# A three-layer feature-crossing tower: the embedding rows kept in DRAM by field, one store a unit, and a new order around them

**Profiler page.** One profiled execution on the slowest core, in us unless ns is written; L12 is line 12 of the kernel. 1 busy time (PEld: TensorE's weight loads), 2 busy tenths in 40 slices (PEclk: granted clock), 3 DMA queues, 4 the chain that ended last, 5 costly groups with the idle time before them and its releaser, 6 DMA issues.

```text
span 208.1 us, 4516 instructions
## 1 busy us (share of the span) xinstructions
PE 179.2 (86%) x1790; PEld 121.4 (58%) x1790; DVE 146.1 (70%) x107; ACT 79.8 (38%) x277; POOL 101.4 (49%) x100
## 2 busy tenths in 40 slices
PE   0094939966989598999999999999999998899995
PEld 0082838763646374657676676766667675556541
DVE  1004680894979895979999999998999979610213
ACT  3000333463271526263617545364454545620310
POOL 3777777787878787887878777500000000000000
PEclk9999696999999999999999999999999999999999
DMA  4375767658589494968869699599679300000000
GB/s 109 79 171 133 229 166 179 157 146 213 166 224 257 94 256 88 274 141 220 232 134 274 143 245 242 122 251 260 143 196 283 102 3 0 0 3 0 0 0 0
DMA packets 30630, 30.88 MB, mean 148 GB/s; under 512 B 16817, under 2 KB 24113, under 8 KB 30610
## 3 DMA queue, kind: packets, MB, share of 16 engines
q1 hardware_dynamic: 14674, 28.25, 49.5%
q10 hardware_dynamic: 12864, 1.55, 5.5%
q0 software_dynamic: 3072, 0.79, 4.0%
HBM read 29.01 MB, written 1.57 MB: 147 GB/s over the span
## 4 chain that ended last, share of the span: by engine, by line
PE 42%; POOL 24%; DMA 15%; issue 8%; DVE 4%; ACT 3%; SPq 2%; ACTq 2%; DVEq 0%
POOL emb L205 24%; PE x_ps L327 19%; DMA x_rows<-emb 8%; DMA ax<-x_rows 4%; PE ps L361 4%; PE x_ps L303 4%; PE x_ps L431 3%; DVE z L233 3%; PE ring L315 3%; PE x_ps L414 3%; PE ring L368 2%; ACT bd L491 2%; DMA emb<-table,idx_sb 2%; PE ring L425 2%; PE ps L347 1%
## 5 line engine op out<-in xcount | busy, mean ns | idle before, releaser
L233 DVE TENSOR_TENSOR z<-ring,ax 128x2048 f32<-128x2048 f32 (+1 forms) x54 | 108.2, 2046 | 19.6 <-PE ring L315 19.6
L205 POOL DMA_INDIRECT emb<-table,idx_sb x96 | 101.2, 1054 | 31.7 <-issue 29.0
L327 PE MATMUL x_ps<-z,w_sb 128*64 128x256 f32 (+1 forms) x864 | 96.6, 368 | 14.1 <-ACT x_sb L446 10.3
L327 PEld LDWEIGHTS x_ps<-z,w_sb 128*64 128x64 f32 x864 | 60.9, 142 | 40.6 <-ACT x_sb L446 15.3
L219 DVE TENSOR_TENSOR z<-ax,rx 128x1536 f32<-128x1536 f32 (+1 forms) x18 | 28.5, 1582 | 15.8 <-DMA rx<-x_rows 11.8
L491 ACT ACTIVATE bd<-ps,mask_sb 128x96 f32<-128x96 f32 (+1 forms) x144 | 35.4, 438 | 0.3 <-PE ps L338 0.2
L446 ACT ACTIVATE x_sb<-x_ps 128x256 f32<-128x256 f32 (+1 forms) x36 | 13.3, 369 | 54.0 <-PE x_ps L303 36.7
L303 PE MATMUL x_ps<-z,w_sb 128*64 128x256 f32 (+1 forms) x216 | 24.3, 361 | 0.4 <-DVE z L219 0.4
L315 PE MATMUL ring<-x_sb,sel_sb 32*128 32x256 f32 (+1 forms) x288 | 18.9, 377 | 1.7 <-ACT x_sb L446 0.9
L303 PEld LDWEIGHTS x_ps<-z,w_sb 128*64 128x64 f32 x216 | 15.3, 141 | 6.8 <-DVE z L219 1.0
L446 ACT ACTIVATE g_sb<-ps 128x416 f32<-128x416 f32 (+1 forms) x18 | 8.6, 479 | 26.1 <-PE ps L361 24.9
(11 more groups left out here) (31 smaller groups left out, 44.1 us busy)
## 6 DMA issues: line engine op xcount, KB each, us to landing
ax<-x_rows SPq DMA_DIRECT2D x23, 384.0 KB
rx<-x_rows SPq DMA_DIRECT2D x23, 384.0 KB
rx<-x_rows SPq DMA_DIRECT2D x18, 192.0 KB
ax<-x_rows SPq DMA_DIRECT2D x18, 192.0 KB
emb<-table,idx_sb POOLq DMA_INDIRECT x96, 2.5
w_sb<-w SPq DMA_DIRECT2D x2, 384.0 KB, 5.0
x_rows<-emb ACTq DMA_DIRECT2D x14, 48.0 KB, 3.6
x0c<-x_rows SPq DMA_DIRECT2D x14, 48.0 KB
```

Source lines behind the costliest of these rows:

```text
L205: nc.gpsimd.indirect_dma_start(out=emb[:, g, :], out_offset=None, in_=table[:, :], in_offset=bass.IndirectOffsetOnAxis(ap=idx_sb[:, g:g + ...
L233: nc.vector.tensor_tensor(z2[:, u % 2, i, 0:J * n * D].rearrange("p (j s n) -> p j s n", j=J, s=2), right[:, :, :, 0:n // 2 * D], left, AL ...
L327: mm = nc.tensor.matmul(x2_ps[s * H:(s + 1) * H, 0:ns], w1_sb[:, i, j], z2[:, u % 2, i, at], start=(i == 0 and j == 0), stop=(i == I - 1 a ...
```

**Timings so far.**

| | us |
|---|---|
| median of 3 runs | 211.18 (210.45 to 211.61) |
| the profiled execution | 209.91 |
| its span in the profile | 208.1 |
| TensorE matmul busy | 179.2 (86%) |
| VectorE busy | 146.1 (70%) |
| GpSimd busy | 101.4 (49%) |
| ScalarE busy | 79.8 (38%) |
| mean DMA rate | 148 GB/s |

**Computes.**

```python
Xk = X0                                   # (512, 24, 16)
for W in (W0, W1, W2):                    # each to 64 outputs
    Wr = W.reshape(24, Xk.shape[1], 64)
    Xk = einsum('bfd,bhd,fho->bod', X0, Xk, Wr)
    outs.append(Xk.sum(axis=2))
z = concatenate(outs, axis=1)
h = relu(concatenate([z, dense_ctx], axis=1) @ W_top1 + b_top1)
y = relu(h @ W_top2 + b_top2) @ W_top3
```

**Patch.** X0 is kept in DRAM as 24 rows, one a field, instead of 16 rows of three fields side by side, of which eight were rotated copies. A unit has one store instead of three, all on ScalarE's queue. `rx` is loaded by four transfers and `ax` by three, each of one field group. X0 for the outer sums is loaded straight into the order of the transpose, so ScalarE's sorting copies go. Stores stand at other places in ScalarE's program, the outer sums and X0's transpose at the head of a unit in TensorE's, `bd` is built earlier in ScalarE's, and layer 1 runs two units ahead from unit 5.

```diff
-SWITCH = 7
+SWITCH = 5
-START_STORES = {0: 3, 1: 4, 6: 9, 7: 10, 8: 11}
-MID_STORES = {4: 7, 5: 8, 8: 12, 9: 13, 10: 14, 11: 15, 12: 16, 13: 17}
-END_STORES = {2: 5, 3: 6}
-PIECES = [1] + [2] * 3 + [4] * 3 + [2] * 11
+EARLY_STORES = {3: 5, 4: 6, 5: 7, 6: 8}
+LATE_STORES = {0: 3, 1: 4, 6: 9, 7: 10, 8: 11, 9: 12, 10: 13, 11: 14, 12: 15, 13: 16, 14: 17}
...
-            if 0 in parts:
-                eng.dma_start(dst[0], src).then_inc(stored[u], 16)
-            if 1 in parts:
-                eng.dma_start(dst[1][:, :, 0:2 * D], src[:, :, D:3 * D]).then_inc(stored_again[u], 16)
-                eng.dma_start(dst[1][:, :, 2 * D:3 * D], src[:, :, 0:D]).then_inc(stored_again[u], 16)
+            src = emb[:, first:first + I * nb].rearrange("p (i b) d -> p i (b d)", i=I)
+            dst = x0_rows[u][0:F * n * D].rearrange("(i p x) -> p i x", i=I, x=nb * D)
+            eng.dma_start(dst, src).then_inc(stored[u], 16)
...
+                by_v(0, 0, V)
+                by_v(1, 0, V)
+                by_v(2, 0, U)
+                by_v(2, U, V)
+                if u >= AXB:
+                    sp.wait_ge(z2_done, products(u - AXB, I - 1))
+                for i in range(I):
+                    by_u(i)
...
+                sp.dma_start(x0i[0:k, u % X0B], rows.rearrange("f (q n) -> (f q) n", n=GB * D))\
+                    .then_inc(x0i_in[u % X0B], 16)
...
             for u in range(UNITS):
                 if u >= 1:
                     main2(u - 1, 2)
+                if u >= 2:
+                    outer_sums(u - 2)
+                x0_by_column(u)
                 if SWITCH < u < LAST:
                     main1(u + 1)
                 main2(u, 0)
-                if u >= 2:
-                    outer_sums(u - 2, u)
-                if u == LAST:
+                if u >= 1:
                     x2_by_column(u - 1)
-                    x0_by_column(u)
                 main2(u, 1)
                 if u <= SWITCH:
                     main1(u + 1)
                 if u < LAST:
-                    if u >= 1:
-                        x2_by_column(u - 1)
-                    x0_by_column(u)
                     replicate(u + 1)
...
             for u in range(UNITS):
-                if u in START_STORES:
-                    store(act, START_STORES[u])
                 if u >= 1:
                     x2_copy(u - 1)
+                if u >= 2:
+                    g_copy(u - 2)
+                if u in EARLY_STORES:
+                    store(act, EARLY_STORES[u])
                 if SWITCH < u < LAST:
                     x1_copy(u + 1)
-                x0_sort(u)
-                if u >= 2:
-                    g_copy(u - 2)
-                if u in MID_STORES:
-                    store(act, MID_STORES[u])
+                bd_build(u)
+                if u >= 1:
+                    x2t_copy(u - 1)
+                if u in LATE_STORES:
+                    store(act, LATE_STORES[u])
                 if u <= SWITCH:
                     x1_copy(u + 1)
-                if u in END_STORES:
-                    store(act, END_STORES[u])
-                if u >= 1:
-                    x2t_copy(u - 1)
-                bd_build(u)
```

More of the change, by code:

```diff
@@ L26 @@
 ROW = UB * I * D
+BO = 16
+BY_V, BY_U = I + 1, I
 COLS = B * F // 128
-AXB, RXB, XCB = 4, 3, 6
+AXB, RXB, X0B = 4, 3, 4
 GB = 8
@@ L44, in products, with landed @@
         return I * u + i + 1
-    def landed(u, buffers):
-        return 16 * sum(PIECES[w] for w in range(u % buffers, u + 1, buffers))
+    def landed(u, buffers, transfers):
+        return 16 * transfers * (u // buffers + 1)
     with ExitStack() as ctx:
@@ L79, in dlrm_tower @@
         rx = sb("rx", [128, RXB, ROW])
-        x0c = sb("x0c", [U * 4, XCB, GB, I, D])
-        x0i = sb("x0i", [I * 32, GB, D])
+        x0i = sb("x0i", [F * UB // GB, X0B, GB * D])
         z1 = sb("z1", [128, 2, I, NU])
@@ L106, in dlrm_tower @@
         stored = [sem("stored_%d" % u) for u in range(UNITS)]
-        stored_again = [sem("stored_again_%d" % u) for u in range(UNITS)]
         ax_in = [sem("ax_in_%d" % b) for b in range(AXB)]
         rx_in = [sem("rx_in_%d" % b) for b in range(RXB)]
-        x0c_in = [sem("x0c_in_%d" % b) for b in range(XCB)]
+        x0i_in = [sem("x0i_in_%d" % b) for b in range(X0B)]
         w0_ready = sem("w0_ready")
@@ L113, in dlrm_tower @@
         rep_done, z2_done, l2_done, x2_copied = sem("rep_done"), sem("z2_done"), sem("l2_done"), sem("x2_copied")
-        x0i_zeroed, x0_sorted, x0_turned, x2_turned, x2t_copied, bd_done = (
-            sem("x0i_zeroed"), sem("x0_sorted"), sem("x0_turned"), sem("x2_turned"), sem("x2t_copied"), sem("bd_done"))
+        x0_turned, x2_turned, x2t_copied, bd_done = (
+            sem("x0_turned"), sem("x2_turned"), sem("x2t_copied"), sem("bd_done"))
         g_done, g_copied = sem("g_done"), sem("g_copied")
@@ L125, in rows_of, with store @@
         def rows_of(u):
-            m = SIZES[u] * I * D
-            return x0_rows[u][0:V * m].rearrange("(v m) -> v m", m=m)
-        def store(eng, u, parts=(0, 1)):
+            m = SIZES[u] * D
+            return x0_rows[u][0:F * m].rearrange("(f m) -> f m", m=m)
+        def store(eng, u):
             n = SIZES[u]
-            eng.wait_ge(gathered[u], 16 * I * n // 16)
+            nb = n // BO
+            eng.wait_ge(gathered[u], 16 * I * nb)
             first = STARTS[u] * F // 128
-            src = emb[:, first:first + I * n // 16].rearrange("p (h i) d -> p h (i d)", i=I)
-            dst = rows_of(u).rearrange("(c h a) (b n) -> c (a b) h n", c=2, h=n // 16, b=n)
-            if 0 in parts:
-                eng.dma_start(dst[0], src).then_inc(stored[u], 16)
-            if 1 in parts:
-                eng.dma_start(dst[1][:, :, 0:2 * D], src[:, :, D:3 * D]).then_inc(stored_again[u], 16)
-                eng.dma_start(dst[1][:, :, 2 * D:3 * D], src[:, :, 0:D]).then_inc(stored_again[u], 16)
+            src = emb[:, first:first + I * nb].rearrange("p (i b) d -> p i (b d)", i=I)
+            dst = x0_rows[u][0:F * n * D].rearrange("(i p x) -> p i x", i=I, x=nb * D)
+            eng.dma_start(dst, src).then_inc(stored[u], 16)
         @block.sync
@@ L144, in load @@
             def load(u):
-                m = SIZES[u] * I * D
+                m = SIZES[u] * D
                 rows = rows_of(u)
[L148 to L178, removed]
+                def by_v(i, first, end):
+                    row = 8 * i + first if 8 * i + first < F else 0
+                    src = rows[row:row + end - first].rearrange("v (a n) -> v a n", a=1)
+                    sp.dma_start(rx[first * U:end * U, u % RXB, i * m:(i + 1) * m],
+                                 src.to_broadcast([end - first, U, m])).then_inc(rx_in[u % RXB], 16)
@@ new lines, in by_u @@
+                def by_u(i):
+                    src = rows[i * U:(i + 1) * U].rearrange("(a u) n -> a u n", a=1)
+                    sp.dma_start(ax[:, u % AXB, i * m:(i + 1) * m],
+                                 src.to_broadcast([V, U, m])).then_inc(ax_in[u % AXB], 16)
+                sp.wait_ge(stored[u], 16)
+                if u >= RXB:
+                    sp.wait_ge(z1_done, u - RXB + 1)
+                by_v(0, 0, V)
+                by_v(1, 0, V)
+                by_v(2, 0, U)
+                by_v(2, U, V)
@@ L180, in _ @@
+                if u >= AXB:
+                    sp.wait_ge(z2_done, products(u - AXB, I - 1))
+                for i in range(I):
+                    by_u(i)
+                if u >= X0B:
+                    sp.wait_ge(x0_turned, u - X0B + 1)
+                k = F * SIZES[u] // GB
+                sp.dma_start(x0i[0:k, u % X0B], rows.rearrange("f (q n) -> (f q) n", n=GB * D))\
+                    .then_inc(x0i_in[u % X0B], 16)
             sp.dma_start(ids_sb[:], ids).then_inc(ids_in, 16)
@@ L186, in _ @@
             sp.dma_start(w1_sb[:], w1).then_inc(w1_in, 16)
-            store(sp, 0, parts=(1,))
             for u in range(UNITS):
@@ L214, in layer1 @@
                 m = n * I * D
-                dve.wait_ge(rx_in[u % RXB], landed(u, RXB))
-                dve.wait_ge(ax_in[u % AXB], landed(u, AXB))
+                dve.wait_ge(rx_in[u % RXB], landed(u, RXB, BY_V))
+                dve.wait_ge(ax_in[u % AXB], landed(u, AXB, BY_U))
                 if u >= 2:
                     dve.wait_ge(l1_done, u - 1)
-                nc.vector.tensor_tensor(z1[:, u % 2, :, 0:n * D].rearrange("p i (b d) -> p i b d", d=D),
-                                        ax[:, u % AXB, 0:m].rearrange("p (b i d) -> p i b d", i=I, d=D),
-                                        rx[:, u % RXB, 0:m].rearrange("p (b i d) -> p i b d", i=I, d=D),
+                nc.vector.tensor_tensor(z1[:, u % 2, :, 0:n * D],
+                                        ax[:, u % AXB, 0:m].rearrange("p (i x) -> p i x", i=I),
+                                        rx[:, u % RXB, 0:m].rearrange("p (i x) -> p i x", i=I),
```

(45 more changed lines are left out.)

**After the run.** The kernel now needs 8.7% more time.

The changed kernel takes 229.88 us (median of 4 runs, 227.56 to 231.31) against 210.81 us for the kernel before (median of 4, 209.96 to 211.61). It is 1.087 times as long, 95% interval 1.076 to 1.098; the run of 231.31 us counts as slow, and this ratio is of the other, fast runs alone. Its profiled execution took 227.56 us, with a span of 225.7 us against 208.1.

What follows compares the result with a forecast made beforehand. VectorE and TensorE together bound the kernel before from unit 8; afterwards a latency loop of 18.2 to 19.2 us per two units against 18 costs 1 to 5 us. Adding 2.5 to 211.2 us, it predicted 213.5 us, range 206.5 to 219.

Steps and rivals of the forecast that it cites:

- The mechanism: From unit 8 on: later stores leave store-to-data latency uncovered, making a loop of 18.2 to 19.2 us for two units, against 18.
- The early gain: Before unit 8: fewer stores and no sorting copies on ScalarE, and x1 of unit 2 passing earlier, worth about 3 us.
- The further 3 us: From unit 5: layer 1 running two units ahead would take away another 3 us of waiting.
- The remainder of the loop: Steady loop outside the latency: 1.75 us layer 1, 2.6 reduction and first product, 1.95 matmuls, 0.9 transposing and copying.
- the latency of 11 to 12 us: Store to usable data: 3.6 us store, about 1 us issue, 6.5 us load flow, with some queueing 11 to 12 us.
- the statement that unit 8 would start about as before: At unit 8: uncovered latency at unit 7 eats the early gain, so the start stays near the earlier kernel's 91.71 us.
- The uncovered part at unit 7: At unit 7: some 5 us of the latency from store to usable data is not covered by other work.
- The other side: Steady stretch: lone store lands in 2 us, latency 10 us, no unit waits, 208 us; faster overall was given 0.36.

**Why the prediction was right on the side and wrong on the size.**

**The mechanism held.** The forecast was that stores issued later leave the way from store to usable data uncovered, and that from unit 8 on the kernel runs in a loop of two units: that latency, layer 1, a first layer 2 product, its matmuls, and the copies in front of the next store. The trace shows the loop: store 11 at 101.22 us, layer 1 of unit 11 at 116.74 us, store 13 at 123.53 us. The main cause of the 19 us by which the kernel became slower is that the way from a unit's store to the use of its data is longer than the time that the program leaves for it. It took 14.7 us on average over units 10 to 17, which with 6.8 us for the rest of the loop gives the measured 10.8 us a unit, instead of 8.95 before. Two parts of the change make it so together, the late stores and two 8-row loads a unit. With the stores at their old places alone the kernel took 215.0 us instead of 229.9, with one 16-row load in place of the two 8-row ones alone 215.7 us, with both 209.2 us. In the kernel before, late stores alone took it from about 211 to 232.4 us in one execution.

**The early gain held.** About 3 us were expected by unit 5; unit 5's layer 2 started 2.8 us earlier, and the 5.19 us wait of unit 2 shrank to 1.03 us. Which part of the change gave it, no run separates. The further 3 us expected of running layer 1 two units ahead from unit 5 did not show, since layer 1 of unit 7 waited for its data.

**The remainder of the loop held.** Outside the latency it was put at about 7 us; measured are 6.8 us.

**The step that failed is the latency of 11 to 12 us**, from the issue of a store to the use of its data. It measured 13.8 to 15.9 us. Most of the error is in the loads. The forecast gave them about 1 us of issue and 6.5 us of flow, taken from the kernel before; from the first load's issue to layer 1 they took 10.3 us on average. There are two reasons. First, the old flow was read short: in the kernel before it lasts about 7.5 us with its tail, and layer 1 of unit 10 starts 9.0 us after the issue of its first load. With 9.0 us the forecast's own loop comes to 9.9 us a unit (an estimate, half of 3.6 + 9.0 + 7.2 us). Second, the old loads were not the new ones: two of the seven loads of a unit now bring 8 rows each instead of 16, and such a load keeps only about half of the DMA engines busy. In the run where all of `rx` came that way, at most 12 packets were in flight at once and 149 GB/s came in, against 20 packets and 272 GB/s with 16-row loads. The store, put at 3.6 us, took 3.5 to 5.2 us. With one 16-row load in place of the two, and the stores as late as ever, the loads took 9.0 us from issue to use, the whole latency was 12.5 us on average, a unit took 9.7 us and the kernel 215.7 us. That is inside the forecast range of 206.5 to 219 us: the 8-row loads, which the sum lacked, are some 14 us of the 19, together with the one issue that they add.

**The same step sank the statement that unit 8 would start about as before.** The uncovered part at unit 7 was put at 5 us and measured 7.73 us; unit 8 started 4.7 us late.

**The two causes share one wait.** Either cure alone gives back 14 to 15 us, both together 20.7 us, since either shortens the same excess of latency over the time that covers it. With both, the kernel took 209.2 us, 0.8% under the kernel before. What the rest of the change gives came early: in that run unit 8 started 3.5 us before its time in the kernel before. Most of it was then lost on TensorE, whose round took 9.31 us instead of 8.87, so that unit 17 started only 0.6 us early.

**The other side** was that a store landing in 2 us would make the latency 10 us, so that no unit of the steady stretch waits. One store in the changed kernel was that quick, that of unit 5, which landed 1.72 us after its issue at 39.81 us. From unit 7 on the shortest took about 3.5 us, and every layer 1 of the steady stretch waited.

**What to carry to other kernels.**

Moving a DMA's issue within an in-order queue changes how much time there is between issue and use: work out the latency from issue to use, set it beside that time, and look whether the use itself releases a later issue, for then the excess is paid every round. When the shape of a transfer changes, do not carry over the flow time of the old one: look at the outermost count of both sides, and in the trace at how many packets are in flight while it runs alone. Count a load from its first issue to the use of its last byte, with the tail. The Trainium skill's "DMA: Bandwidth & Descriptors", section "Rules for kernel authors", asks for an outermost size that is a multiple of 16; here two 8-row loads beside five wide ones, in a loop where latency counted, cost 14 us of 230, with the one issue that they add.

**What the runs showed of the hardware that was not expected.**

- 128 KB loads of 8 rows, each broadcast to 8 partitions, had at most 12 packets in flight at once and brought 149 GB/s on average, in the run where all of `rx` came that way. 16-row loads of the same 2 KB pieces had up to 20 in flight and brought 272 GB/s, in the run with one 16-row load in place of the two 8-row ones.
- A store of 48 KB landed after anything from 1.72 us (unit 5 of the changed kernel) to 5.15 us (unit 11). With the one 16-row load, stores landed after 3.4 and after 5.2 us in two units in a row. What makes the difference was not tested.
- Two issues more a unit, with pieces of 1 KB instead of 2 KB for two thirds of `rx`, cost 8.5 us in one execution, most of it before unit 8; in the loop a unit took 11.0 us instead of 10.8. How much of it is the issue (0.6 us each) and how much the shorter pieces stays open.
